# Reordering a decoder layer's first query chain and its weight splits in iteration 14

**Profile.** One profiled execution on the slowest core, in us unless ns is written; L12 is line 12 of the kernel. 1 busy time (PEld: TensorE's weight loads), 2 busy tenths in 40 slices (PEclk: granted clock), 3 DMA queues, 4 the chain that ended last, 5 costly groups with the idle time before them and its releaser, 6 DMA issues.

```text
span 477.4 us, 16298 instructions
## 1 busy us (share of the span) xinstructions
PE 423.2 (89%) x6928; PEld 292.1 (61%) x6928; DVE 348.6 (73%) x544; ACT 319.3 (67%) x675; POOL 297.9 (62%) x249
## 2 busy tenths in 40 slices
PE   3338968798999999999999999999989699989996
PEld 2125747265676776766766767767766486555674
DVE  7364537987778877778877778777778744869796
ACT  6415622466887788888788887878877497464563
POOL 7789467989686685685685765857837461544100
PEclk9856986699999999999999999999999799999999
DMA  6477338556858867568559489295343000000000
GB/s 156 148 134 137 113 86 224 128 151 135 193 155 131 182 155 140 163 143 172 149 107 209 133 121 172 103 114 157 123 96 85 2 2 3 1 0 1 25 1 18
DMA packets 78120, 53.30 MB, mean 112 GB/s; under 512 B 62968, under 2 KB 69216, under 8 KB 78048
## 3 DMA queue, kind: packets, MB, share of 16 engines
q1 hardware_dynamic: 76136, 50.88, 48.0%
q0 software_dynamic: 1248, 0.85, 0.7%
q10 hardware_dynamic: 664, 0.52, 0.4%
HBM read 17.05 MB, written 0.46 MB: 37 GB/s over the span
## 4 chain that ended last, share of the span: by engine, by line
PE 72%; DVE 11%; ACT 5%; POOL 5%; DMA 3%; issue 2%; ACTq 1%; SPq 1%; DVEq 0%; POOLq 0%
PE ps L1042 18%; PE ps L867 13%; PE ps L1018 6%; PE ps L375 4%; PE ps L377 4%; PE ps L376 4%; PE ps L870 4%; DVE mx L1625 3%; PE ps L1166 3%; PE ps L795 2%; PE ps L798 2%; PE ps L796 2%; DVE mself L1485 2%; PE ps L877 2%; PE ps L900 2%
## 5 line engine op out<-in xcount | busy, mean ns | idle before, releaser
L1625 DVE TENSOR_REDUCE mx<-ps 120x2 f32<-120x1000 f32 x192 | 221.1, 1195 | 58.4 <-PE ps L1018 58.4
L1319 ACT ACTIVATE p<-ps 125x448 f32<-125x448 f32 x288 | 141.6, 549 | 19.3 <-PE ps L1042 15.7
L1042 PE MATMUL ps<-qall,ks 128*125 128x224 f16 x768 | 127.8, 272 | 5.9 <-DMA qall<-mrow 1.9
L1042 PEld LDWEIGHTS ps<-qall,ks 128*125 128x125 f16 x768 | 76.7, 137 | 44.0 <-issue 19.1
L625 POOL TENSOR_TENSOR k<-k,zero 128x500 f16<-128x500 f32 x48 | 49.8, 1037 | 66.7 <-ACT k L1245 52.2
L867 PE MATMUL ps<-p,v 125*27 125x168 f32 x1152 | 65.3, 312 | 0.1
L629 POOL TENSOR_TENSOR k<-k 128x500 f16<-128x500 f32 x48 | 54.4, 1134 | 3.8
L1319 ACT ACTIVATE wnat<-ps 125x448 f32<-125x448 f32 x96 | 47.1, 542 | 9.8 <-PE ps L1042 9.8
L611 POOL TENSOR_TENSOR ch<-ctx,ch 128x1536 f16<-128x1536 f32 x16 | 49.8, 3110 | 1.5 <-DMA ct<-ch 0.3
L1018 PE MATMUL ps<-ks,qall 31*56 31x500 f16 x768 | 43.7, 404 | 3.9 <-DVE mx L1625 3.3
L601 POOL TENSOR_TENSOR ch<-ctx,zero 128x1536 f16<-128x1536 f32 x16 | 44.0, 2748 | 2.5 <-issue 2.4
(11 more groups left out here) (198 smaller groups left out, 771.7 us busy)
## 6 DMA issues: line engine op xcount, KB each, us to landing
ks<-k SPq DMA_DIRECT2D x48, 375.0 KB
ctx<-in_ctx SPq DMA_DIRECT2D x16, 672.0 KB
ctx<-in_L_ffn_W SPq DMA_DIRECT2D x48, 64.0 KB, 2.2
ks<-brow SPq DMA_DIRECT2D x32, 46.9 KB
ctx<-in_ctx SPq DMA_DIRECT2D x16, 78.0 KB
ct<-ch SPq DMA_TRANSPOSE x32, 6.3
qall<-q POOLq DMA_DIRECT2D x12, 42.0 KB, 3.2
xs<-in_x SPq DMA_DIRECT2D x1, 448.0 KB, 4.0
```

The lines of the kernel that those rows point to most:

```text
L1042: last = mm(stb[score_bank(r, c, s, half)][0:KP, 224 * (g % 2):224 * (g % 2) + 224], ks[c % 3][:, g, KP * s:KP * s + KP], qall[:, g, :, 3 ...
L1319: A(p[s % 4][0:KP, 448 * half:448 * half + 448], stb[score_bank(r, c, s, half)][0:KP, 0:448], ACT.Exp, scale=SCALE).then_inc(exp_done, 1)
L1625: V.tensor_reduce(mx[:, h:h + 2, k // 2], mxb[0:120, 2 * pair:2 * pair + 2, 0:CH], axis=AX.X, op=ALU.max).then_inc(mx_read, 1)
```

**Old kernel.**

| | before |
|---|---|
| median of 3 runs (lowest, highest) | 479.01 us (478.52, 479.05) |
| the profiled execution, its own time | 479.18 us |
| its span in the profile | 477.4 us |
| mean granted TensorE clock, share of full | 0.942 |
| busy PE / PEld | 423.2 us (89%) / 292.1 us (61%) |
| busy DVE / ACT / POOL | 348.6 (73%) / 319.3 (67%) / 297.9 us (62%) |
| chain that ended last, by engine | PE 72%, DVE 11%, ACT 5%, POOL 5%, DMA 3% |
| idle of PE before the scores (line 1042) | 5.9 us, 1.9 of it for the DMA of a row of maxima |

**Computes.**

```python
x = x + _L0_attn_ref(_layernorm(x), qkv_w, qkv_b, proj_w, proj_b)      # self-attention, 56 x 56
x = x + _L0_xattn_ref(_layernorm(x), ctx, ctx, bias, Wq, Wk, Wv, Wo)   # q: (16,56,128), k and v: (16,1500,128)
x = x + _L0_ffn_ref(_layernorm(x), Wg, W1, W2, W3, Ws1, Ws2, Ws3)
# xattn: scores = q @ k.T / sqrt(8) + bias; softmax over 1500 keys; probs @ v; @ Wo.T
# ffn: scores = softmax(xf @ Wg); top 4; y[tok] += swiglu(xf[tok], W1[e], W2[e], W3[e]) * w, at most CAP tokens
#      per expert; plus swiglu(xf, Ws1, Ws2, Ws3)
```

**Modification.** Nothing is computed otherwise; pieces of the engines' lists change places.

- Self-attention steps: TensorE's output projection of step 5 goes ahead of that step's value products and picks. The transposes of the normalised tiles and the copies behind them go from the start of step 7 to the end of step 6, and step 7's query projection goes ahead of its value products. VectorE does the addition, statistics, normalisation and second query half ahead of normalising picked heads.
- Query stores: the three that ScalarE issued go to SyncE (two) and GpSimd (two in place of one).
- Before the loop: step 9 goes ahead of the first maximum round. The second output projection, VectorE's addition and the statistics go ahead of rounds 1 and 2; one value projection follows round 1.
- Iteration 14: GpSimd splits weight units 8 and 9 before sending the maxima of iteration 13, units 10 to 13 ahead of the reciprocal deviation, then waits until VectorE has normalised, and splits unit 14; 15 and 16 come after the constants. VectorE normalises after the maximum round of d = 2 instead of d = 1.

```diff
@@ -299,7 +299,7 @@
         kself2_ok = sem("kself2_ok")
         kself_in = [sem(f"kself_in{n}") for n in range(2)]
         qs_ok = [sem(f"qs_ok{n}") for n in range(3)]
-        qx_ok = [[sem("qx0_sp"), sem("qx0_pool"), sem("qx0_act")], [sem("qx1_pool")]]
+        qx_ok = [[sem("qx0_sp"), sem("qx0_pool")], [sem("qx1_pool")]]
         vself_psum = sem("vself_psum")
         vself_ok = sem("vself_ok")
         mself_psum = sem("mself_psum")
@@ -520,6 +520,8 @@
             sp.wait_ge(st_done, 2)
             sp.wait_ge(q1_ok, 3)
             query_rows(sp, 1, 0, 0, 0, qx_ok[0][0])
+            sp.wait_ge(q2_ok, 3)
+            query_rows(sp, 1, 0, 2, 1, qx_ok[0][0], (0, 1))
             load_ctx(3)
             transpose_ctx(2)
             load_ctx(4)
@@ -662,7 +664,7 @@
             pool.wait_ge(q1_ok, 3)
             query_rows(pool, 1, 0, 1, 0, qx_ok[0][1])
             pool.wait_ge(q2_ok, 3)
-            query_rows(pool, 1, 0, 2, 1, qx_ok[0][1], (0,))
+            query_rows(pool, 1, 0, 2, 1, qx_ok[0][1], (2, 3))
             split_first(2)
             split_second(2)
             for j in range(3):
@@ -703,6 +705,8 @@
                 if i >= B - 5:
                     for u in range(NW * (i - B + 5), NW * (i - B + 6)):
                         split_unit(u)
+            for u in range(2 * NW, 2 * NW + 2):
+                split_unit(u)
             memset(ones_h[:], 1.0)
             memset(before[:], 1.0).then_inc(route_consts, 1)
             nc.gpsimd.iota(expert_no[:], pattern=[[1, NE]], base=0, channel_multiplier=0,
@@ -711,18 +715,19 @@
             select(out=before[:], in_=before[:], compare_op=ALU.is_gt, fill=0.0, base=0,
                    pattern=[[1, 128]], channel_multiplier=-1).then_inc(route_consts, 1)
             send_maxima(B - 3)
-            for u in range(2 * NW, 3 * NW + 1):
+            for u in range(2 * NW + 2, 3 * NW + 2):
                 split_unit(u)
             rstd_of(2, 0)
-            for u in range(3 * NW + 1, 4 * NW):
-                split_unit(u)
+            pool.wait_ge(xn_ok, 2 * TT + TILES[0][1])
+            split_unit(3 * NW + 2)
             send_maxima(B - 2)
             memset(pairsel[:], 0.0).then_inc(pairsel_step, 1)
             for n, row0 in enumerate((0, 32)):
                 pool.wait_ge(pairsel_step, n + 1)
                 select(out=pairsel[:], in_=pairsel[:], compare_op=ALU.not_equal, fill=1.0, base=-row0,
                        pattern=[[-2, NP], [-1, 2], [0, HE]], channel_multiplier=1).then_inc(pairsel_step, 1)
-            split_unit(NP)
+            for u in range(3 * NW + 3, UNITS):
+                split_unit(u)
 
             def second_part(s):
 
@@ -924,17 +929,22 @@
                             last = mm(vbank[64 * u:64 * u + S, 0:D], a[:, S * b:S * b + S], w[:, SELF_W + 2],
                                       start=first, stop=final)
                     last.then_inc(vself_psum, 1)
-                if s == Q_STEP:
-                    pe.wait_ge(chain_read, 1)
-                    transpose_norm(1, 0, 3, chain_psum)
                 if 0 <= s - 3 < PAIRS:
                     pe.wait_ge(misc_read, self_index(s, "tr"))
                     if s == PAIRS:
                         pe.wait_ge(exp_done, PAIRS)
                     tr(turn_bank(s)[:, 0:128], tok[:], ident[:]).then_inc(misc_done, 1)
+                if s == Q_STEP:
+                    pe.wait_ge(xt2_ok, 3)
+                    a, z = QX[0]
+                    split_matmul(chain_bank[:, 0:z - a], wt1[:, CROSS_W], wt2[:, CROSS_W], xt1[:, a:z], xt2[:, a:z]
+                                 ).then_inc(chain_psum, 1)
                 if s in PREP:
                     b, use = PREP[s]
                     prepare[use[0]](0, b, int(use[1]))
+                if s == OUT_STEP:
+                    pe.wait_ge(misc_read, self_index(s, "tr") + 1)
+                    out_project(0, 0, chain_bank, chain_psum)
                 if 0 <= s - 1 < PAIRS:
                     pe.wait_ge(vself_ok, s)
                     pe.wait_ge(exp_done, s)
@@ -947,17 +957,12 @@
                     pe.wait_ge(o_read, s - 1)
                     pick_pair(pick_bank(s))
 
-                if s == OUT_STEP:
-                    pe.wait_ge(misc_read, self_index(s, "tr") + 1)
-                    out_project(0, 0, chain_bank, chain_psum)
-                if s == Q_STEP:
-                    pe.wait_ge(xt2_ok, 3)
-                    a, z = QX[0]
-                    split_matmul(chain_bank[:, 0:z - a], wt1[:, CROSS_W], wt2[:, CROSS_W], xt1[:, a:z], xt2[:, a:z]
-                                 ).then_inc(chain_psum, 1)
+                if s == Q_STEP - 1:
+                    pe.wait_ge(chain_read, 1)
+                    transpose_norm(1, 0, 3, chain_psum)
 
             pe.wait_ge(pick_ok, 1)
-            for s in range(PAIRS + 1):
+            for s in range(PAIRS + 2):
                 self_step(s)
 
             def late_use(half, use):
@@ -1006,8 +1011,8 @@
                     if part_of(b):
                         pe.wait_ge(qx_ok[1][0], 3 * HG * 16)
                     else:
-                        for n, sent in enumerate((4, 5, 3)):
-                            pe.wait_ge(qx_ok[0][n], sent * 16)
+                        for sent in qx_ok[0]:
+                            pe.wait_ge(sent, 6 * 16)
                     pe.wait_ge(*keys_in(r, c + off))
                 for j in range(HG):
 
@@ -1110,15 +1115,14 @@
             pe.wait_ge(prep_read, len(PREP))
             pe.wait_ge(misc_read, self_index(PAIRS - 1, "sel") + 1)
             max_round(0, -2, 2, 0)
-            self_step(PAIRS + 1)
+            self_step(PAIRS + 2)
             value_project(0, 0, 0)
-            max_round(0, -2, 2, 1)
-            self_step(PAIRS + 2)
-            value_project(0, 0, 1)
-            max_round(0, -2, 2, 2)
             pe.wait_ge(misc_read, BEFORE_LOOP)
             out_project(0, 1, flat_bank(0, 640), o_psum)
+            max_round(0, -2, 2, 1)
+            value_project(0, 0, 1)
             value_project(0, 0, 2)
+            max_round(0, -2, 2, 2)
             pe.wait_ge(prep_read, len(PREP_ORDER))
             iteration(0, -1)
             pe.wait_ge(q2_ok, 4)
@@ -1272,11 +1276,13 @@
                         act.wait_ge(pv_done, s - 1)
                     A(p[s % 2][0:120].rearrange("p (a c) -> p a c", a=2), sbank[0:120, :, 0:448], ACT.Exp,
                       scale=SCALE).then_inc(exp_done, 1)
-                if s == Q_STEP:
-                    norm_out(1, 0, 3, chain_psum, 2)
                 if 0 <= s - 3 < PAIRS:
                     act.wait_ge(misc_done, self_index(s, "tr") + 1)
                     A(attn[:, 2 * S * (s - 3):2 * S * (s - 2)], turn_bank(s)[:, 0:2 * S], ACT.Copy).then_inc(misc_read, 1)
+                if s == Q_STEP:
+                    act.wait_ge(chain_psum, 3)
+                    a, z = QX[0]
+                    A(q1[:, a:z], chain_bank[:, 0:z - a], ACT.Copy).then_inc(q1_ok, 1)
                 if s in PREP:
                     b, use = PREP[s]
                     take[use[0]](0, b, int(use[1]))
@@ -1286,20 +1292,14 @@
                         act.wait_ge(misc_done, self_index(s, "sel") + 1)
                     A(osb_pair[:].rearrange("p k u q -> p u k q"),
                       ps[:, 6:8, 0:224].rearrange("p u (k q) -> p u k q", k=4), ACT.Copy).then_inc(o_read, 1)
-                if s == Q_STEP:
-                    act.wait_ge(chain_psum, 3)
-                    a, z = QX[0]
-                    A(q1[:, a:z], chain_bank[:, 0:z - a], ACT.Copy).then_inc(q1_ok, 1)
-                    act.wait_ge(q2_ok, 3)
-                    query_rows(act, 1, 0, 2, 1, qx_ok[0][2], (1, 2, 3))
+                if s == Q_STEP - 1:
+                    norm_out(1, 0, 3, chain_psum, 2)
 
             self_max_rows(0)
             self_max_rows(1)
-            for s in range(PAIRS + 2):
+            for s in range(PAIRS + 3):
                 self_step(s)
-            take_values(0, 0, 0)
-            self_step(PAIRS + 2)
-            for j in (1, 2):
+            for j in range(3):
                 take_values(0, 0, j)
 
             def normalize_rest():
@@ -1514,18 +1514,6 @@
                     V.tensor_tensor(v[2][0:120, s % 2].rearrange("p (h e) -> p h e", h=H)[:, :, 0:HD],
                                     vbank[0:120, 0:D].rearrange("p (h e) -> p h e", h=H),
                                     bv[0:120].rearrange("p (h e) -> p h e", h=H), ALU.add).then_inc(vself_ok, 1)
-                if s == Q_STEP:
-                    norm_out(1, 0, 3, xt2_ok)
-                if s == 0:
-                    dve.wait_ge(bias_step, 2)
-                    V.scalar_tensor_tensor(bias_lo, bias_lo, -BIG, braw_rows[32:48], ALU.mult, ALU.add).then_inc(brow_ok, 1)
-                if 0 <= s - 2 < PAIRS:
-                    dve.wait_ge(misc_done, self_index(s, "sel") + 1)
-                    normalize(s - 2, pick_bank(s), 2 * S, rec_pair, misc_read)
-
-                if s == 2:
```

(23 more changed lines are left out.)

**After the run.** Change in run time: -1.1%.

| | before | after |
|---|---|---|
| median (lowest, highest) | 478.76 us (478.20, 479.05) | 473.34 us (472.82, 474.96) |
| ratio, 95% interval | 1 | 0.9891 (0.9871 to 0.9911) |
| the profiled execution, span | 479.18 us, 477.4 us | 473.19 us, 471.4 us |
| busy PE / DVE / ACT / POOL | 423.2 / 348.6 / 319.3 / 297.9 us | 423.8 / 345.6 / 319.2 / 298.4 us |
| granted clock, mean | 0.942 | 0.942 |

The kernel is 5.4 us faster. The engines do the same work; only VectorE's busy time falls, by 3.0 us.

A forecast was written before the change was run, and what follows sets the result against it. The prediction saw two stretches: a chain to the first queries where no engine is full, and iteration 14, where VectorE is last. 479.0 - 2.0 - 2.2 = 474.8 us, range 472.6 to 477.7.

The forecast's parts named there:

- The term that was too small: Iteration 14: GpSimd held, VectorE's normalisation behind the last maximum round; 2.7 us less 0.5 for late weight splits: 2.2 us.
- The deduction for the late splits: Iteration 14: 0.5 us taken off the gain because the late weight splits now meet VectorE's routing.
- The front: First output projection through normalisation to first cross-attention queries, no engine full; reordering it and its stores gains 2.0 us.
- first query store 2.5 us earlier: Chain to the first cross-attention queries: the first query store starts 2.5 us earlier than 63.22.
- the lower of the two figures given: SyncE's six query stores: the last one gains 0.5 us at 0.98 us each; otherwise some 2 us without two slow issues.
- The second output projection moved ahead closes VectorE's gaps: Before the loop: projection ahead of two maximum rounds closes VectorE's gaps somewhat; no size of its own, within the 2 us.
- The rival on the slower side: SyncE's longer issue list delays queries and VectorE, held by earlier projection and statistics, starves maximum rounds: 481 us; slower, chance 0.04.

The follow-up runs named there:

- The chain alone: Kernel before with only the chain to the first queries moved ahead in self-attention steps 5 to 7, and their stores on SyncE and GpSimd: 477.05 us, ratio 0.9987.

**Why the prediction was right, and where its terms were off.**

The forecast was 474.8 us, 4.2 less than before; measured were 473.3 us, 5.4 less, inside the range of 472.6 to 477.7.

- **Main cause, shown.** In iteration 14 VectorE was the engine that TensorE waited for (2.9 us at the longest), and GpSimd's weight splits slowed it. With the rearrangement of iteration 14 alone the kernel took 474.61 us against 478.16 (ratio 0.9931, 0.9897 to 0.9965), about two thirds of the gain. With GpSimd held back and VectorE's order untouched, four normalising operations took 1.11 us instead of 3.43, and the kernel took 475.65 us. The prediction read this from two rows of the kernel before: 0.84 us for a tile beside the splits, 0.30 beside an idle GpSimd.
- **The term that was too small.** The prediction put iteration 14 at 2.2 us: 2.7, because TensorE's own work was thought to fill part of the room, less 0.5 for splits that would now meet VectorE's routing. By itself the rearrangement measured 3.5 us. Up to the end of the token tiles' transposes the stretch shrank by 3.6 us in every kernel with all its edits (15.36 to 11.77), where the prediction had 2.7. TensorE hid its scores behind the moved normalisation rather than filling the room, and waited 0.9 us for the normalised tiles. The prediction also left out the clock: in the kernel before, TensorE waited 2.9 us for VectorE, its granted clock fell from 1.00 to 0.50 until about 381 us, and the work next to the transposes took 9.0 us; with the clock at 1.00 throughout it took 8.2.
- **The deduction for the late splits was about right.** In the changed kernel the next picks' normalising took 0.75 us instead of 0.25 and a cast ahead of it 0.34 instead of 0.18, 0.7 us together on the chain that ended last, against 0.5 forecast. The gain by the clock covers it, so the total from the transposes to the end, 98 us in both kernels, doesn't show it. Counted past both, the stretch is 3.7 us shorter (27.91 to 24.19).
- **The front: put at 2.0 us, and not shown to bring anything by itself.** With all front changes and iteration 14 as before the kernel took 477.11 us against 478.05 (ratio 0.9976, 0.9944 to 1.0008); the changed kernel's 5.4 us less the 3.5 of iteration 14 give about 2. So by the medians it is 1 to 2 us, and alone not separable from none. The step "first query store 2.5 us earlier" measured 1.8, and 1.0 to 2.4 over the four kernels with these changes. SyncE's last issue went 0.6 us earlier, near the lower of the two figures given.
- **Some luck in the sum.** Iteration 14 was put 1.3 us too low and the front 0 to 1 us too high, so the two errors partly cancel.
- **"The second output projection moved ahead closes VectorE's gaps" failed as a gain of its own.** That order alone measured slower: 479.53 us against 478.16 (ratio 1.0033, 1.0001 to 1.0064, barely clear of no change). A likely reason, argued from the trace: step 9's picks at half clock now stand ahead of the first maximum round, which started 2.05 us later. In the changed kernel the earlier chain makes up for just that: the first reduction starts at 69.79 us, 69.84 before. The chain alone took 477.05 us and the chain with the new order 477.11, each about 1 us less than the kernel before beside it; so beside the chain the new order neither gains nor costs anything that these runs show.
- **The rival on the slower side** (a longer issue list on SyncE, rounds starved by the earlier statistics, 481 us) didn't come. With the chain alone the first round did wait 2.71 us for the stores, yet started 1.5 us earlier than before. That the order alone measured slower is the part of it that these runs bear out.
- **Where the front's gain lies** is argued from the traces, not shown by a time: from the first query store to GpSimd's later ones the kernels with the front as before took 34.8 to 35.3 us and those with the whole front changed 34.6 to 35.7, so what is gained lies ahead of the first store, which came at 60.9 to 62.2 us instead of 63.1 to 63.2. Its size stays open: executions of the same front differ by 3 us by iteration 14, in the steps ahead, in a DMA's landing and in when the clock rises.

On the mechanism in iteration 14: in the kernel before, each of the four normalising operations lasted on the mean as long as one of GpSimd's (0.86 us, beside 0.82 to 0.91), whose own durations did not change. The two reductions of the first round, from PSUM, took 2.31 us beside splits in the kernel before and 2.31 beside a GpSimd idle but for the first 0.3 us in the one after. The Trainium skill, "SBUF — State Buffer", section "Who interferes with whom", says that VectorE and GpSimd share one pair of ports as an exclusive lock, held for a whole instruction; `tensor_scalar` can take part when its operands allow a two-port mode, an operation with two SBUF inputs does beside a GpSimd instruction that reads SBUF, and on this chip reductions never do. By that rule an operation waits for the GpSimd instruction under way, and the trace agrees: 3.43 us for four, 0.83 against 0.25 us for the operation with two inputs, and no change in the reductions. That holding GpSimd removes the slowing is shown by the run; that a lock is the way in which it slows rests on these durations and the page.

**What to carry to other kernels.**

When a short chain of VectorE operations over SBUF ends last, look at what GpSimd runs in the same microseconds; if it is work that nobody awaits yet, hold it until the chain is through, and look at which operation it meets instead: here 0.7 us of the gain went back to the next picks. Take an idle engine's backlog (here two units in a gap of 7 us) before the collision, so that holding costs nothing later. A wait that you remove from TensorE can be worth more than its length, because the clock behind it may have fallen too. And measure reorderings one at a time: the new order before the loop, forecast to close gaps, measured 1.5 us slower by itself and brought nothing beside the rest.

**What the runs showed of the hardware.**

- A lock-like slowing of VectorE by GpSimd, in whole instructions: 0.86 us per normalising operation in the four kernels where the splits ran beside it, 0.28 in the four where GpSimd was held, the same to 0.01 us within each group.
- Six DMA issues on SyncE took 4.71 to 5.21 us, so 0.79 to 0.87 each; GpSimd's took 0.54 to 0.55 each. Moving issues from ScalarE to SyncE freed ScalarE (before, its next copy waited 3.40 us behind them), and SyncE's list stayed the last to end (67.14 us before, 66.56 after).
- In iteration 14 TensorE's clock fell behind a wait of 2.9 us (1.00 to 0.50 at about 374 us) and stayed at 1.00 where its longest wait was 0.9 us. Before the loop, though, keeping TensorE busier did not keep its clock. Windows of the kernel before and of the one after (window, us; PE, PEld, DVE, ACT, POOL busy; granted clock, DMA share, GB/s):

```profile
64.00:68.00 4.00, 1.13 (x7) 1.13 (x7) 0.00 (x0) 0.26 (x1) 3.98 (x6) 0.86 0.17 43
68.00:72.00 4.00, 3.04 (x21) 2.21 (x20) 2.77 (x5) 0.81 (x2) 3.92 (x2) 0.50 1.08 221
```

```profile
64.00:68.00 4.00, 2.90 (x45) 2.31 (x45) 0.61 (x3) 1.07 (x3) 3.98 (x4) 0.63 0.20 44
68.00:72.00 4.00, 3.83 (x30) 3.26 (x30) 2.74 (x5) 0.55 (x2) 3.92 (x3) 0.50 1.07 217
```

With the picks no longer held up, TensorE was busy for 2.90 us of these four instead of 1.13, and yet the clock fell to its lower level, 1.2 GHz, in both, and sooner in the busier one.
